# Attention scores on TensorE: the masks of the second half moved behind the scores of the first half

**Profiler page.** One profiled execution on the slowest core, in us unless ns is written; L12 is line 12 of the kernel. 1 busy time (PEld: TensorE's weight loads), 2 busy tenths in 40 slices (PEclk: granted clock), 3 DMA queues, 4 the chain that ended last, 5 costly groups with the idle time before them and its releaser, 6 DMA issues.

```text
span 156.0 us, 5166 instructions
## 1 busy us (share of the span) xinstructions
PE 137.9 (88%) x2188; PEld 86.6 (55%) x2188; DVE 89.7 (58%) x154; ACT 90.1 (58%) x175; POOL 40.5 (26%) x77
## 2 busy tenths in 40 slices
PE   6779999988986959989899798997999999999770
PEld 2357888655654636757667476674766555333110
DVE  0046645597696698687686877868724032225331
ACT  3035667535553477757758577585675875873600
POOL 8970774637184390201002011020010000000000
PEclk9999999999999999999999999999999999999999
DMA  3899857996710000614406244000000000001111
GB/s 95 315 334 249 313 120 212 201 202 147 191 47 6 4 4 11 168 42 102 108 10 151 58 96 110 8 4 4 4 6 4 4 0 4 0 0 67 67 67 67
DMA packets 15350, 14.06 MB, mean 90 GB/s; under 512 B 1248, under 2 KB 13024, under 8 KB 15200
## 3 DMA queue, kind: packets, MB, share of 16 engines
q1 hardware_dynamic: 14896, 12.75, 30.0%
q10 hardware_dynamic: 432, 0.99, 1.9%
HBM read 6.26 MB, written 1.05 MB: 47 GB/s over the span
## 4 chain that ended last, share of the span: by engine, by line
PE 72%; DVE 15%; DMA 5%; issue 2%; ACT 2%; SPq 2%; ACTq 0%
PE bank L852 11%; PE pair L758 8%; PE bank L758 6%; PE pair L748 5%; DVE mx L524 5%; PE pair L645 5%; PE bank L664 4%; DVE mx L533 4%; PE pair L937 3%; PE bank L679 3%; DMA wexp<-in_wexp_dram 3%; PE bank L748 3%; PE bank L958 3%; PE bank L673 3%; PE bank L948 3%; PE bank L655 3%
## 5 line engine op out<-in xcount | busy, mean ns | idle before, releaser
L418 ACT ACTIVATE PB<-bank 128x512 f32<-128x512 f32 x80 | 43.4, 594 | 22.0 <-PE bank L758 21.3
L852 PE MATMUL bank<-PB,vaug 128*32 128x64 f32 (+3 forms) x512 | 24.0, 305 | 0.0
L758 PE MATMUL pair<-stack 62*64 62x64 bf16 (+3 forms) x512 | 23.6, 234 | 0.0
L758 PE MATMUL bank<-stack 64*64 64x64 bf16 (+3 forms) x512 | 23.4, 234 | 0.0
L528 DVE TENSOR_REDUCE mx<-pair 128x4 f32<-128x1024 f32 x16 | 19.6, 1223 | 3.7 <-PE pair L758 3.6
L748 PE MATMUL pair<-cb 64*128 64x128 bf16 (+1 forms) x96 | 13.4, 239 | 8.3 <-DVE mx L535 3.4
L533 DVE TENSOR_REDUCE mx<-pair 128x4 f32<-128x768 f32 x16 | 15.3, 957 | 6.2 <-PE pair L758 6.0
L758 PEld LDWEIGHTS pair<-stack 62*64 62x64 bf16 x512 | 15.3, 106 | 4.7 <-issue 1.6
L852 PEld LDWEIGHTS bank<-PB,vaug 128*32 128x32 f32 x512 | 13.0, 109 | 5.4 <-issue 1.5
L758 PEld LDWEIGHTS bank<-stack 64*64 64x64 bf16 x512 | 15.2, 106 | 0.9
L325 POOL TENSOR_TENSOR mt<-mx,pa 128x64 f32<-128x64 f32 x8 | 2.5, 315 | 49.4 <-DVE mx L535 49.3
(11 more groups left out here) (87 smaller groups left out, 219.5 us busy)
## 6 DMA issues: line engine op xcount, KB each, us to landing
stack<-parts SPq DMA_DIRECT2D x48, 128.0 KB, 2.9
wexp<-in_wexp_dram SPq DMA_DIRECT2D x7, 386.5 KB, 5.8
out_dram<-Y SPq DMA_DIRECT2D x4, 256.0 KB, 2.5
xT<-in_xT_dram ACTq DMA_DIRECT2D x2, 256.0 KB, 4.5
stack<-in_qc_dram SPq DMA_DIRECT2D x4, 128.0 KB, 3.7
stack<-in_kc_dram SPq DMA_DIRECT2D x4, 128.0 KB, 3.6
xT<-in_xT_dram SPq DMA_DIRECT2D x1, 512.0 KB, 6.7
pf<-in_pf_dram SPq DMA_DIRECT2D x1, 455.0 KB, 5.6
```

The costliest lines, as they stand in the source:

```text
L418: nc.scalar.activation(PB[kind][1 - k][:, :], T_ps[n % 3], ACT.Exp).then_inc(t_taken, 1)
L758: return nc.tensor.matmul(ps[64 * c:64 * c + 64, at:at + 64 * w], s[rows, head, x, 64 * block:64 * block + 64], s[rows, head, 1 - x, seen] ...
L852: last = nc.tensor.matmul(O_ps[32 * j:32 * j + 32, seen:seen + 64 * w], vaug[i][:, block, 4 * h + j, :], PB[kind][a][:, at:at + 64 * w], s ...
```

**Timings so far.**

| | before |
|---|---|
| time, median of 3 | 157.8 us |
| profiled execution, its own time | 157.8 us |
| span in the profile | 156.0 us |
| TensorE matmul busy | 137.9 us (88%) |
| TensorE weight load busy | 86.6 us (55%) |
| VectorE busy | 89.7 us (58%) |
| ScalarE busy | 90.1 us (58%) |
| granted TensorE clock | 0.998 |

**Computes.**

```python
def attention(x):                              # B=8, S=256, H=16 heads, hd=8
    q, k, v = heads(x @ Wq + bq), heads(x @ Wk + bk), heads(x @ Wv + bv)
    # heads 0-7 see keys up to the query, heads 8-15 keys from the query on
    bias = concat([slopes * tril(rel) + triu(NEG, 1), slopes * triu(-rel) + tril(NEG, -1)])
    scores = einsum('bhqd,bhkd->bhqk', q, k) / sqrt(hd) + bias
    out = einsum('bhqk,bhkd->bhqd', softmax(scores), v)
    return merge(out) @ Wf + bf

x = x + attention(gated_mlp(x, expert=argmax(cond_8)))
x = x + ffn(lora_linear(x, cond_8))
```

**Patch.** In `both_units` the loop over the two halves is one loop and no longer two: the masks of half 1, and the wait for its T bank, now stand behind the scores of half 0. The matmuls, their operands and the semaphores are the same. The S side is signalled once, behind both halves, as before; the T side behind each half, as before. `s_unit` and `t_unit`, which run before and after these 31 units, are untouched.

```diff
                 ahead, now = segments("S", kind), segments("T", other)
-                s_ps = [s_bank(("S", n))[:, 512 * k:512 * (k + 1)] for k in range(2)]
-                t_ps = [T_ps[T_AT["T", 2 * m + k] % 3] for k in range(2)]
                 for k in range(2):
-                    mask("S", s_ps[k], kind, k)
+                    s_ps = s_bank(("S", n))[:, 512 * k:512 * (k + 1)]
+                    t_ps = T_ps[T_AT["T", 2 * m + k] % 3]
+                    mask("S", s_ps, kind, k)
                     t_free(("T", 2 * m + k))
-                    mask("T", t_ps[k], other, 1 - k)
-                for k in range(2):
+                    mask("T", t_ps, other, 1 - k)
                     for x in range(max(len(ahead), len(now))):
                         for c in range(2):
                             if x < len(ahead):
-                                s_last = score("S", s_ps[k], b, k, ahead[x], c, x == len(ahead) - 1)
+                                s_last = score("S", s_ps, b, k, ahead[x], c, x == len(ahead) - 1)
                             if x < len(now):
-                                t_last = score("T", t_ps[k], i, 1 - k, now[x], c, x == len(now) - 1)
+                                t_last = score("T", t_ps, i, 1 - k, now[x], c, x == len(now) - 1)
                     t_last.then_inc(t_done, 1)
                 s_last.then_inc(s_done, 1)
```

**Estimate beforehand.** TensorE was taken to bound the stretch where the change acts. 157.8 us plus 4.3 us for added shape steps less 0.3 us of gain gave 161.8 us, range 158.4 to 164.8.

**Outcome.** Run time went up by 3.9%.

The kernel now takes 163.81 us, the median of 4 runs (163.65 to 164.46), against 157.78 us, the median of 4 runs too. The ratio is 1.039, with a 95% interval of 1.036 to 1.042: slower by 6.0 us. Medians and ratios here are of runs at a like granted clock; one run of the last experiment, 170.57 us at a clock of 0.957, is left out for that. The span in the profile goes from 156.0 to 161.8 us, with the same 2188 matmuls.

The account below looks back on a forecast made before the run.

Parts of the forecast that it names:

- TensorE bounds the stretch: In the 31 joint units TensorE holds 72% of the chain of waits, so a longer unit there lengthens the kernel.
- Two more steps between shapes: Mid-unit, one more step from scores to masks and one back: 0.10 to 0.20 us a unit, taken as 0.14.
- All 31 units at one price: Every joint unit pays the same 0.14 us for the added steps: 31 x 0.14 = 4.3 us.
- A gain of 0.3 us: Ahead of the first half's scores, the wait for the second T bank goes, giving back 0.3 us.
- The 1.0 us in 4 places: TensorE's idle time ahead of masks that ended with ScalarE's exp, 1.0 us in all before the change.
- The way to the other side: Mid-unit, the other row half streams over the pause; steps cost nothing, exp waits go: 156.9 us; faster by over 0.2%: 0.13.
- The chain through VectorE: Where VectorE is on the chain (15%), its maxima start when the unit's last score ends, so they come later too.

Follow-up runs that it names:

- the last experiment: Against the kernel before, only the T mask of half 1, with its wait, moved between the halves: 165.24 us against 158.75 us, ratio 1.042.

**Why the prediction was right in its direction and cause, and low on the price of a unit.**

The main cause is the step between tile shapes. TensorE takes nothing new for about 0.11 us whenever it goes between a 64x128 mask and a 64x64 score, and the changed order has two more such steps in each of the 31 units that hold masks and scores of both sides (the joint units). One extra 64x128 matmul of zeros between the halves, with all masks left ahead, made the kernel 163.97 us, where the change made it 163.81; the same zeros as two 64x64 matmuls made it 158.30. With all masks of the joint units cut to 64x64, the changed order took 154.70 us and the old one 154.99, so moving the masks costs nothing measurable once the shapes agree.

- TensorE bounds the stretch, so a longer unit is a longer kernel: right for most of it. In the steady stretch five units went from 9.87 to 11.13 us, and the whole difference reached the end. The first units are the exception. The wait for VectorE ahead of the second went from 0.96 to 0.68 us, and TensorE reached the fourth with the lead of 0.17 us that it had at the first (58.65 against 58.82 us). VectorE's row maxima ran there almost without idle time: the trace of before shows six of its operations in a row, beginning at 54.37 to 58.95 us, with no wait for TensorE noted, and that of after a wait of 0.19 us among them, at 56.81. That this slack took the first three units' steps is read from the two traces; no run took it away.
- Two more steps between shapes, 0.10 to 0.20 us a unit, taken as 0.14: the mechanism was right and the size too low; this is the term that was missed. A unit grew by 1.26 / 5 = 0.25 us in the steady stretch, above the whole stated span: two steps of 0.11 us, from the two kernels with zeros, and some 0.03 us left over. The levelling of the masks over the two row halves may explain the rest: in four of five units one side's mask has 128 elements in a row and the other's 256, and a mask of 256 is recorded 0.05 us longer (0.28 against 0.23 us), so that an estimate gives 4 x 0.05 / 5 = 0.04 us a unit. The reason given for the low value, that S and T sit on different rows and hide part of it, was wrong. A score on the rows that the wide matmul of zeros left alone still started 0.13 us behind it. The Trainium skill, TensorEngine Tiling (Array Packing), section Key Properties, says that changing the tiling mode, and not just the tile, drains TensorE. By that rule, the trace agrees: the pause came with the wide zeros and not with the square ones, and held on both row halves.
- All 31 units at one price: the trace shows 20 units at 0.25 us = 5.06 us, the last two at 0.56 us together, and the first nine at 0.48 us together: the first eight cost 0.96 us, and the ninth gave 0.48 us back. So the steps cost 6.6 us where 4.3 us were forecast. The small price per unit and the full count partly made up for each other, which is luck: 31 units at 0.25 us would be 7.8 us. 163.81 us lay inside the range of 158.4 to 164.8, 2.0 us above the forecast of 161.8.
- A gain of 0.3 us, as the first half no longer waits for the second T bank: this was there, and a little larger. It came in one place, the ninth joint unit. Before, TensorE waited there for ScalarE's exp twice, 0.28 and 0.32 us, and took 2.17 us from the unit's first mask to the transposes behind it; after, it noted no such wait and took 1.69 us. With one wide matmul of zeros in the old order, so with the same two steps and nearly the same arrival, it again took 2.17 us. The new order thus gave back 0.48 us, once. The 1.0 us in 4 places that the forecast started from was read too widely: 0.4 us of it, in two places, lie in units that the change doesn't touch.
- The way to the other side, that the other row half streams on over the steps and the kernel comes to 156.9 us, failed on the same point: the whole array stops. (157.8 us less the 1.0 us of waits is 156.8.)
- The chain through VectorE shifted as forecast: one VectorE wait of 0.29 us ahead of a unit's masks stands in both traces, and ends 1.57 us later (80.99 against 79.42), with the unit that feeds it.

**What to carry to other kernels.**

Count the steps between tile shapes in TensorE's stream, and keep matmuls of one shape together. If a small matmul of another shape must stand among them, cut it to their shape, even at twice the instructions: here 148 more matmuls brought 157.75 us down to 154.99 us in the old order. The new order had a real use here, as it hid waits for ScalarE's exp, but only in one unit, for 0.48 us; taking a single step of 0.11 us out of every unit, by cutting the masks, brought 2.8 us. Look for the price in the starts of neighbouring matmuls: no idle time was noted for it, and TensorE's busy time rose from 137.9 to 145.7 us with the same work.

**What was not expected of the hardware.**

The price of a step doesn't depend on how little the odd matmul does. One with 64 elements in each row, once a unit, cost 6.2 us in all (163.97 against 157.75 us), and moving one of the four mask groups cost no less than moving two (ratio 1.042 against 1.039, with intervals that overlap). Over such a step weights aren't loaded ahead either: those of the score behind the wide zeros went in only with the score itself, 0.13 us behind the zeros, while those of the 64x64 zeros went in 0.11 us ahead of them. Cut to 64x64, masks and scores overlap so freely that a mask of half 1 starts within 0.01 us of the last scores of half 0 (81.14 and 81.15 us), and then the order of the masks made no difference that the runs tell apart: 154.70 us (154.07 to 155.44) and 154.99 us.
